# Shared-expert chunks and weight loads of an attention plus mixture-of-experts kernel placed elsewhere: other queue, other engines, other order

## What was changed

- The seven weight loads are issued from ScalarE's queue, at places of the timetable, instead of from SyncE's, where they stood between other transfers; the rounding stages get later places.
- The chunks have new steps: the first in step -3, which is new, and the last three in steps 9 to 11 instead of 33, 35 and 37. The `down` products move up as well, the last from step 41 to 28.
- The product that makes the row lists of the first round (`idx`) and the first six gathers go behind the first chunk.
- The two 16-bit parts of a chunk's hidden values, both made by GpSimd, are made by ScalarE (`hidden_first`) and VectorE (`hidden_second`) in a list entry of their own, one step behind as a rule.
- From tile 24 the gate and up product alternates between two PSUM banks, and it waits for the tile before the last instead of the last.
- Fetches begin at step 33 instead of 34, and combines follow 2 steps behind instead of 3.
- The norm behind attention subtracts the mean and multiplies in one GpSimd operation, without the shift that VectorE computed; its places and the last sequence's steps move by some units. The square roots stay on ScalarE.

```diff
 FINISH = {
-    "ct0": (0, 11), "ct1": (0, 13), "wo0": (0, 13), "wo1": (1, 1), "ln_sqrt": (1, 4), "ln_apply": (1, 6),
+    "ct0": (0, 11), "ct1": (0, 13), "wo0": (0, 13), "wo1": (1, 1), "ln_sqrt": (1, 2), "ln_apply": (1, 4),
     "xt0": (1, 12), "x_high0": (1, 14), "xt1": (2, 0), "x_high1": (3, 3), "logits": (3, 8),
 }
 FINISH_THIRD = {
-    "ct0": (0, 11), "ct1": (0, 13), "wo0": (1, 1), "wo1": (1, 1), "ln_sqrt": (1, 4), "ln_apply": (1, 6),
-    "xt0": (1, 11), "x_high0": (1, 12), "xt1": (1, 12), "logits": (2, 0), "x_high1": (2, 4),
+    "ct0": (0, 9), "ct1": (0, 10), "wo0": (0, 13), "wo1": (0, 14), "ln_sqrt": (0, 15), "ln_apply": (1, 1),
+    "xt0": (1, 10), "x_high0": (1, 12), "xt1": (1, 12), "logits": (2, 0), "x_high1": (2, 4),
 }
 LAST_FINISH = {
-    1: ("ct0", "ct1"), 2: ("wo0", "wo1"), 3: ("ln_sqrt", "ln_apply"), 5: ("xt0", "xt1"), 6: ("x_high0", "x_high1"), 7: ("logits",),
+    -1: ("ot",), 1: ("ct0", "ct1"), 2: ("wo0", "wo1"), 3: ("ln_sqrt", "ln_apply"), 6: ("xt0", "xt1"), 7: ("x_high0", "x_high1"), 8: ("logits",),
 }
...
 WEIGHTS = {
-    ("w_high", 0): ((13, 2), (13, 3)), ("w_low", 0): ((13, 4), (13, 5)), ("w_high", 1): ((13, 5),), ("w_low", 1): ((13, 7),),
-    ("w_high", 2): ((13, 7), (13, 9)), ("w_low", 2): ((13, 9), (13, 11)),
-    ("w_high", 3): ((13, 14), (14, 0)), ("w_low", 3): ((14, 1), (14, 3)),
-    ("w_high", 4): ((14, 10), (14, 12)), ("w_low", 4): ((14, 12), (14, 14)),
-    ("w_high", 5): ((15, 0), (15, 2)), ("w_low", 5): ((15, 3), (15, 5)),
+    ("w_high", 0): ((13, 8), (13, 9)), ("w_low", 0): ((13, 10), (13, 11)), ("w_high", 1): ((13, 12),), ("w_low", 1): ((13, 14),),
+    ("w_high", 2): ((13, 15), (14, 0)), ("w_low", 2): ((14, 1), (14, 3)),
+    ("w_high", 3): ((14, 5), (14, 7)), ("w_low", 3): ((14, 8), (14, 10)),
+    ("w_high", 4): ((14, 12), (14, 14)), ("w_low", 4): ((14, 14), (15, 0)),
+    ("w_high", 5): ((15, 2), (15, 4)), ("w_low", 5): ((15, 5), (15, 7)),
+}
+WEIGHT_LOADS = {
+    ("w_load", 0): (12, 10), ("w_load", 1): (12, 10), ("w_load", 2): (12, 11), ("w_load", 3): (13, 12), ("w_load", 4): (14, 4),
+    ("w_load", 5): (14, 11), ("w_load", 6): (15, 9),
 }
...
-    ("idx", 0): (18, 0),
 }
 LAST_ROUTING = {
-    8: ("centre",), 9: ("expert_exp",), 10: ("weigh",), 11: ("top0",), 12: ("top1",), 13: ("shares",), 15: ("pos",), 16: ("bases",),
-    17: ("experts",), 18: ("picked",), 19: ("slots",), 20: ("hi_hot",), 21: ("lo_hot0",), 23: ("idx",),
+    9: ("centre",), 10: ("expert_exp",), 11: ("weigh",), 12: ("top0",), 13: ("top1",), 14: ("shares",), 15: ("pos",), 16: ("bases",),
+    17: ("experts",), 18: ("picked",), 19: ("slots",), 20: ("hi_hot",), 21: ("lo_hot0",), 22: ("idx",),
 }
-DOWN_AT = {0: (3, 5, 7, 9), 1: (11, 13, 15, 17), 2: (31, 32, 34, 36), 3: (38, 39, 40, 41)}
-LATE_CHUNKS_AT = (-2, -2, -1, -1, 0, 1, 2, 3, 4, 33, 35, 37)
-FETCH_AT = range(34, 34 + NT - TILES)
-COMBINE_LAG = 3
+LEAD = 3
+CHUNKS_AT = (-3, -2, -2, -1, -1, 0, 1, 2, 3, 9, 10, 11)
+DOWN_AT = {0: (4, 5, 6, 7), 1: (8, 12, 13, 14), 2: (16, 17, 19, 20), 3: (22, 24, 26, 28)}
+GU_FROM = 24
+FETCH_AT = range(33, 33 + NT - TILES)
+COMBINE_LAG = 2
 
 
 def after_loop():
 
-    order = [("w_high", (len(WPIECES) - 1, p)) for p in range(WPIECES[-1])]
-    for k in range(-2, NR + 2):
-        order += [("w_low", (len(WPIECES) - 1, k + 2))] if k + 2 < WPIECES[-1] else []
+    order = []
+    last = len(WPIECES) - 1
+    for k in range(-LEAD, NR + 2):
+        for n, at in enumerate(CHUNKS_AT):
+            if at == k:
+                order += [("shared_gate", n), ("shared_up", n)]
+            if at == k and n > 0 and CHUNKS_AT[n - 1] >= k - 1:
+                order.append(("shared_parts", n - 1))
+            if at == k - 1 and CHUNKS_AT[n + 1:n + 2] not in ((k - 1,), (k,)):
+                order.append(("shared_parts", n))
+        p = k + LEAD
+        if p < WPIECES[last]:
+            order += [("w_high", (last, p)), ("w_low", (last, p))]
+        if k == -LEAD:
+            order += [("idx", 0)] + [("t_gather", j) for j in range(XRING)]
+        order += [(name, NG - 1 if name == "ot" else B - 1) for name in LAST_FINISH.get(k, ())]
         for kind, j in (("t_gu", k), ("t_ht", k - 1), ("t_xt", k + 2), ("t_y", k - 2)):
...
-    for (name, r), (i, u) in (PROJECTION_WEIGHTS | ROUTING).items():
+    for (name, r), (i, u) in (PROJECTION_WEIGHTS | WEIGHT_LOADS | ROUTING).items():
         put(i, u, name, r)
     for G in range(NG):
...
-    for n, places in enumerate(EARLY_AT):
-        for part, (i, u) in zip(("shared_gate", "shared_up"), places):
-            put(i, u, part, n)
-    for j in range(XRING):
-        put(18, 1, "t_gather", j)
     return table
 
 
...
 
         ps_o = banks[5]
         ps_gen = banks[6:8]
-        ps_gate, ps_up, ps_gu = banks[2], banks[3], banks[0]
+        ps_gate, ps_up = banks[2], banks[3]
         ps_ys, ps_y, ps_x, ps_h = (banks[n][:, 0:H] for n in (1, 4, 5, 6))
+
+        def gu_bank(j):
+
+            return banks[7] if j >= GU_FROM and j % 2 else banks[0]
 
...
-                if i == NG - 3:
-                    sp.wait_ge(w_low, w_count(1))
-                    load_routed(3)
-                if i == NG - 2:
-                    for w in (4, 5):
-                        sp.wait_ge(w_low, w_count(w - 2))
-                        load_routed(w)
-                if i == NG - 1:
-                    sp.wait_ge(w_low, w_count(5))
-                    sp.dma_start(w_raw[0:FH, :], wdT).then_inc(ld_w[6], 16)
...
+                    pe.wait_ge(h_ready, j - 1 if j > GU_FROM + 1 else j)
+                if j == GU_FROM + 1:
+                    after_turn(pe, TURNS[-1])
                 for c in range(HC):
                     for p, (jx, jw) in enumerate(PASSES):
-                        ins = nc.tensor.matmul(ps_gu[:, 0:GU], xg[j % 2][:, jx, c, :], wr_sb[c][:, jw, bass.ds(expert[j] * GU, GU)],
+                        ins = nc.tensor.matmul(gu_bank(j)[:, 0:GU], xg[j % 2][:, jx, c, :], wr_sb[c][:, jw, bass.ds(expert[j] * GU, GU)],
                                                start=(c == 0 and p == 0), stop=(c == HC - 1 and p == 2))
                 ins.then_inc(gu_done, 1)
 
...
-                    act.wait_ge(score_ready, (NG - 2) * UNITS)
+                    act.wait_ge(score_ready, NG * UNITS)
                 else:
                     act.wait_ge(up_taken, n)
-                if n < EARLY:
-                    nc.scalar.activation(gact[0:R, :], ps_gate[0:R, :], ACT.Tanh, scale=0.5 / WSCALE).then_inc(act_done, 1)
+                nc.scalar.activation(gact[0:R, :], ps_gate[0:R, :], ACT.Silu, scale=1.0 / WSCALE).then_inc(act_done, 1)
+
+            def hidden_first(n):
+
+                R = frows(FEATURES[n][1])
+                act.wait_ge(up_taken, n + 1)
+                nc.scalar.activation(hid[n][0:R, 0, :], hfull[n % 2][0:R, :], ACT.Copy).then_inc(hid_high, 1)
+
+            def load_weights(w):
+
+                if w == 0:
+                    for t in range(2):
+                        act.wait_ge(split3[t], HC * B)
+                    act.wait_ge(feat_ready, 2 * B)
+                    nc.scalar.dma_start(w_raw[:, 0:4 * FS].rearrange("p (c f) -> p c f", c=HC),
+                                        wguT[:, E * GU:FALL].rearrange("(c p) f -> p c f", p=P)).then_inc(ld_w[0], 16)
+                elif w == 1:
+                    act.wait_ge(ready, TURN[("kt1", B - 1)] + 1)
+                    rd = w_raw[:, WRAW[1]:WRAW[1] + NS * H].rearrange("p (f n) -> p f n", f=NS)
+                    nc.scalar.dma_start(rd[:, 0:NS - 1, :], wsdT[0:(NS - 1) * P, :].rearrange("(f p) n -> p f n", p=P)).then_inc(ld_w[1], 16)
+                    nc.scalar.dma_start(rd[0:frows(NS - 1), NS - 1, :], wsdT[(NS - 1) * P:FS, :]).then_inc(ld_w[1], 16)
+                elif w < 6:
+                    if w == 2:
+                        act.wait_ge(ready, TURN[("memory", B - 1)] + 1)
+                    else:
+                        act.wait_ge(w_low, w_count((0, 2, 3)[w - 3]))
+                    c, half = divmod(w - 2, 2)
+                    nc.scalar.dma_start(w_raw[:, WRAW[w]:WRAW[w] + 4 * GU], wguT[c * P:(c + 1) * P, half * 4 * GU:(half + 1) * 4 * GU])\
+                        .then_inc(ld_w[w], 16)
                 else:
-                    nc.scalar.activation(gact[0:R, :], ps_gate[0:R, :], ACT.Silu, scale=1.0 / WSCALE).then_inc(act_done, 1)
+                    act.wait_ge(w_low, w_count(5))
+                    nc.scalar.dma_start(w_raw[0:FH, :], wdT).then_inc(ld_w[6], 16)
 
             def expert_exp(r):
 
...
 
-            def hidden_parts(n):
-
-                R = frows(FEATURES[n][1])
-                pool.wait_ge(up_taken, n + 1)
-                nc.gpsimd.tensor_copy(hid[n][0:R, 0, :], hfull[n % 2][0:R, :]).then_inc(hid_high, 1)
-                pool.wait_ge(hid_high, n + 1)
...
-                        row = x_sb[:, b * TILES + t, :]
```

(67 more changed lines are left out.)

## What the kernel has to compute

```python
# attention block, 16 heads of 16
q, k, v = x @ Wq.T, x @ Wk.T, x @ Wv.T; q, k = rope(q), rope(k)
k_feat, q_feat = elu(k) + 1, elu(q) + 1
mem_out = (q_feat @ (k_feat.T @ v)) / (q_feat @ k_feat.sum(tokens))
attn = softmax(q @ k.T / 4) @ v
x = layernorm(x + (sigmoid(gate) * mem_out + (1 - sigmoid(gate)) * attn) @ Wo.T)
# mixture block: 8 experts of width 176, two per token, and a shared one of width 352
w, e = top_k(softmax(x @ gate_weight.T), 2); w = w / w.sum()
routed = sum_k w[k] * (silu(x @ w_gate[e[k]].T) * (x @ w_up[e[k]].T)) @ w_down[e[k]].T
shared = (silu(x @ sw_gate.T) * (x @ sw_up.T)) @ sw_down.T
x = layernorm(x + routed + shared)
```

## The kernel as it stood

| what | value |
|---|---|
| median of 3 runs | 520.91 us |
| the profiled execution's own time | 516.85 us |
| span of that execution | 514.7 us |
| PE (TensorE) busy | 442.4 us, 86% |
| DVE (VectorE) busy | 363.4 us, 71% |
| ACT (ScalarE) busy | 307.6 us, 60% |
| POOL (GpSimd) busy | 240.4 us, 47% |

### One profiled run, no edit

One profiled execution on the slowest core, in us unless ns is written; L12 is line 12 of the kernel. 1 busy time (PEld: TensorE's weight loads), 2 busy tenths in 40 slices (PEclk: granted clock), 3 DMA queues, 4 the chain that ended last, 5 costly groups with the idle time before them and its releaser, 6 DMA issues.

```text
span 514.7 us, 8881 instructions
## 1 busy us (share of the span) xinstructions
PE 442.4 (86%) x2690; PEld 237.6 (46%) x2690; DVE 363.4 (71%) x839; ACT 307.6 (60%) x629; POOL 240.4 (47%) x260
## 2 busy tenths in 40 slices
PE   5479899999999999997898888798999999997820
PEld 2225343534445535343334332355687866775610
DVE  1878988677886878987795979273446674445985
ACT  0624798588896788873775868532646455442451
POOL 6128943377154881531120430683753343378752
PEclk9859999999999999999797999799999999998965
DMA  5999090900716407129412230200223344334555
GB/s 195 113 124 288 3 120 6 123 5 12 83 32 91 77 1 91 34 41 174 150 37 79 70 86 2 70 25 31 83 76 94 101 120 111 100 99 117 138 142 182
DMA packets 37039, 45.30 MB, mean 88 GB/s; under 512 B 6155, under 2 KB 32363, under 8 KB 36907
## 3 DMA queue, kind: packets, MB, share of 16 engines
q1 hardware_dynamic: 33251, 34.51, 32.9%
q0 software_dynamic: 3744, 10.23, 8.1%
HBM read 21.72 MB, written 10.22 MB: 62 GB/s over the span
## 4 chain that ended last, share of the span: by engine, by line
PE 59%; DVE 14%; POOL 7%; DMA 6%; ACT 5%; issue 5%; SPq 3%; POOLq 0%; ACTq 0%; DVEq 0%
PE bank L812 8%; PE bank L920 8%; PE bank L855 7%; PE bank L938 7%; PE bank L777 5%; PE bank L880 5%; PE bank L828 3%; PE bank L657 3%; DMA linear<-wguT 3%; DVE mx L1635 2%; PE bank L741 2%; SPq L564 2%; PE bank L652 2%; POOL work L1209 2%; PE bank L840 2%
## 5 line engine op out<-in xcount | busy, mean ns | idle before, releaser
L1635 DVE TENSOR_REDUCE mx<-bank 128x1 f32<-128x512 f32 x256 | 164.4, 682 | 32.4 <-PE bank L920 31.7
L1136 ACT ACTIVATE probs_w<-bank 128x512 f32<-128x512 f32 x256 | 143.5, 598 | 46.8 <-PE bank L938 46.5
L920 PE MATMUL bank<-stack 96*128 96x512 bf16 x256 | 98.3, 398 | 11.8 <-DMA stack<-work 10.4
L938 PE MATMUL bank<-stack 99*128 99x512 bf16 x256 | 97.1, 389 | 13.1 <-ACT probs_w L1136 12.4
L812 PE MATMUL bank<-probs_w,v_sb 128*32 128x512 f32 x512 | 70.8, 626 | 0.0
L920 PEld LDWEIGHTS bank<-stack 96*128 96x128 bf16 x256 | 25.7, 101 | 69.6 <-DVE mx L1635 37.1
L855 PE MATMUL bank<-work,stack 128*128 x276 | 49.5, 316 | 4.5 <-DVE stack L1525 2.7
L1009 ACT ACTIVATE stack<-bank 128x176 f32<-128x176 f32 x46 | 14.6, 317 | 59.0 <-PE bank L855 59.0
L938 PEld LDWEIGHTS bank<-stack 99*128 99x128 bf16 x256 | 24.9, 99 | 52.3 <-ACT probs_w L1136 40.4
L1237 POOL CAST mpart<-mneg 16x128 bf16<-16x128 f32 x16 | 4.5, 280 | 83.0 <-DVE mneg L1311 83.0
L880 PE MATMUL bank<-probs_w,stack 88*128 x276 | 38.4, 276 | 0.9 <-DVE stack L1531 0.9
(11 more groups left out here) (184 smaller groups left out, 806.7 us busy)
## 6 DMA issues: line engine op xcount, KB each, us to landing
stack<-work SPq DMA_DIRECT2D x96, 128.0 KB, 5.6
y_rows<-stack SPq DMA_DIRECT2D x46, 128.0 KB, 2.5
linear<-wguT SPq DMA_DIRECT2D x5, 704.0 KB, 6.2
xT_sb<-xT SPq DMA_DIRECT2D x4, 512.0 KB, 7.7
x_sb<-x SPq DMA_DIRECT2D x1, 2048.0 KB, 15.6
x_rows<-x_sb SPq DMA_DIRECT2D x4, 512.0 KB, 5.4
out<-x_sb SPq DMA_DIRECT2D x16, 128.0 KB, 3.1
linear<-wdT SPq DMA_DIRECT2D x1, 1408.0 KB
```

What stands on the lines that cost most here:

```text
L920: nc.tensor.matmul(banks[max_bank(n)][:, :], qk[0:KS, 0, i % RING, h, t * P:(t + 1) * P], qk[0:KS, 1, i % RING, h, :], start=True, stop=Tr ...
L938: nc.tensor.matmul(banks[bank][:, :], qk[0:KS + 3, 1, j % RING, h, t * P:(t + 1) * P], qk[0:KS + 3, 0, j % RING, h, :], start=True, stop=T ...
L1136: nc.scalar.activation(probs[:, n % 8, :], banks[score_bank(n)][:, :], ACT.Exp, scale=SCALE)\
L1635: nc.vector.tensor_reduce(mx[:, i % 2, h * TILES + t:h * TILES + t + 1], banks[max_bank(n)][:, :], AX_X, ALU.max)\
```

## Forecast, written ahead of the run

TensorE was taken to bound the kernel up to about 450 us, then GpSimd's fetches and VectorE's combines. First fetch 447 plus 14 minus 13, near 448; plus 59 gives 507 against 514.7, or 513 us, range 504 to 520.

## Timing with the edit

Change in run time: +1.3%.

The changed kernel is slower: 526.6 us median (525.96 to 527.39, 4 runs) against 520.12 us (517.9 to 521.43, 4 runs), a ratio of 1.013 with a 95% interval of 1.0089 to 1.017. Its profiled execution took 527.39 us, with a span of 525.5 us.

The account below looks back on a forecast made before the run.

Parts of the forecast that it names:

- forecast gain of 8 us: Whole kernel: 507 us against 514.7, about 8 us less, or 513 us; chance of faster 0.78.
- a stall near 267 us: In the loop: a stall of 4.33 us on a weight transfer and reduced TensorE clock after it, removed for 5 us.
- three kinds of gaps: Ahead of the first fetch: weight-transfer stall 5 us, loop's end 4 us, tile steps without fillers 4 us; 13 in all.
- hiding the list product behind the first chunk: At the loop's end: a chunk of 2.76 us fills the waits of list product, weight rounding and first chunk; 4 us.
- the tail: From the first fetch on: fetches and combines bound it, about 40 us, then 19 us to the end; 59 us.
- three chunks and six down products in front of the first fetch: Moved ahead of step 33, at 2.76 us a chunk and 0.98 us a product: 14 us in front of the first fetch.
- filled steps: In 417 to 440 us: spreading fillers and a second bank give 0.3 us for some 12 steps, 4 us.
- the fetch's earlier step: First fetch: earlier step and no wait for a chunk's parts move it from about 453 to 447 us.
- The rival that was named for a slower kernel: Ahead of the first fetch: gaps give back only 3 of 13 us, fetch ten us later, about 523 us; slower 0.10.

## Looking back

### Why the prediction was wrong

**The main cause is the slower form of a GpSimd operation, which was not in the forecast at all.** The change rewrote the norm behind attention on GpSimd from multiply, add to subtract, multiply, and saved VectorE one small operation. The forecast put this at nothing and gave no reason. It takes 1.21 us instead of 0.55 us for 128 rows of 256 elements, 2.6 us more for each sequence, in a place where the row maxima of a group wait behind it. With the old form put back and all else of the change kept, the kernel took 519.3 us instead of 526.6 us; with the new form alone in the kernel before, it took 527.2 us instead of 519.7 us. Both say about 7 us, the whole of the measured loss (526.6 against 520.1 us). Why the forecast gain of 8 us is missing too is another matter, told below under the weight loads and the gaps.

**How 2.6 us become 7.** With the rest of the change, the delay pushed the 4 KB transfers of the row maxima from 287.5 us to 291.7 us, and the last of them behind a weight load of 1408 KB, issued at 292.5 us by another engine. It took 9.0 us, TensorE stood still for 3.7 us and then ran at a granted clock of 0.76. When the load was issued well behind the transfers and the slow form kept, the kernel took 521.8 us, so 4 to 5 of the 7 us are this collision; the rest was not taken apart. In this kernel and five variants the last small transfer went out between 0.2 us ahead of such a load and 2.6 us behind it, and it took 8.7 to 10.2 us each time; sent 2.2 us ahead of the load, with the old form, it took 1.8 us. Moving the load by 11 units only changed which group it hit (524.5 us). The Trainium skill, "DMA: Bandwidth & Descriptors", section "Queues, rings and completion order", says that the queues of SyncE and ScalarE share the same 16 DMA engines, which take turns between them packet by packet, and that a transfer's semaphore increment lands only after every earlier write of its engine, across the queues. If only the first acted, a small transfer should wait for about a packet; by the second it waits for the writes ahead of it, and the measured 9.0 us fit that better, though the one sent 0.2 us ahead of the load took 8.7 us as well. No run here separates the two.

**The gain of the weight loads was real, but in another place.** The forecast took 5 us for a stall near 267 us. Nothing came back there: from the middle of group 13 of the loop's 16 to the start of group 15 the kernel before took 26.2 us, the changed kernel 27.9 us, and that with the norm's form and places put back 28.0 us. The gain is in the wait at 236 to 252 us, which the forecast did not count: the kernel before had TensorE busy 10.2 of 16 us there, as ScalarE waited 5.9 us for a load that SyncE issued only after twelve other transfers. From the start of group 13 to half a group later it took 16.1 us before and 7.7 us after. This is what the load's issue from the other queue and the later place of the rounding behind it give together; they were not tried apart. Nothing of it reached the end, because the changed kernel arrived there 8.7 us late.

For this the norm's form or its places are each enough. The places put the square root of the first two sequences, with two table loads of 1.2 and 1.3 us, ahead of the output's eviction and the next exponentials on ScalarE. The form alone, in the kernel before, cost 6.8 us by group 13; with the old form and the new places it was 7.2 us (0.9 of them there already in group 1). With both put back (the places for the first two sequences) it was 0.8 us, and the kernel took 515.7 us against 519.6 us, faster by 0.9%. That is 4 us, about half of the 8 us that were forecast for the whole change. The places alone put back, with the slow form kept, gave nothing (526.3 us), as the collision grew to a wait of 6.1 us. The two costs hide each other, so they don't add up.

**How much the gaps gave back.** The forecast put the first fetch at 453 - 6 + 14 us, less 13 us from three kinds of gaps. It came at 464.4 us in the changed kernel, so in these terms the gaps gave back less than nothing; at 456.0 us with the old form, which is 5 of the 13 us; and at 453.7 us with form and places put back, 7 of the 13 us. The trace of the kernel before ran 3 us faster than its median, so these counts can be up to 3 us low; even so, without the norm's two costs the sum was too high.

**The end of the loop.** The forecast took 4 us from hiding the list product behind the first chunk. From the middle of group 15 to the first expert tile (tile 0) the kernel with the old form took 52.2 us against 52.7 us before, with one more chunk of 2.6 us ahead of tile 0: about 3 us, nearly the size forecast, though no run has this part of the change alone. In the changed kernel it took 59.6 us; the wait for the transfer above and the lower clock behind it lie in this stretch.

**The moved chunks and the tail.** The forecast paid 14 us for three chunks and six down products in front of the first fetch, took 4 us back from filled steps and 6 us for the fetch's earlier step. Between tile 0 and tile 30 stand two of these chunks and eight down products more than before, 13.4 us at the forecast's prices; the changed kernel lost 9.3 us there (7.7 us late at the first, 17.0 us at the other), so the 4 us fit. From tile 30 to the first fetch it then took 9.8 us instead of 15.6 us, so the 6 us fit too. The forecast said that fetches and combines bound the tail. From the first fetch to the end of the span it took 61.1 us, where 59 had been forecast and 61.5 us were measured before: right within 2 us. The chain that ended last does run over GpSimd's fetches from 467 to 491 us. So the place of the first fetch decides. It was forecast at 448 us and came at 464.4 us, and all but about 2.5 us of that error were there by tile 0.

**The rival that was named for a slower kernel** (gaps give back little, time about 523 us) described the fetch, which came 11 us late, but not the reason. The gap at group 13 did give back 8 us; two costs that the rival did not name had taken them ahead of it.

### What to carry to other kernels

Price every rewritten instruction by a measured row of the same form on the same engine, above all on GpSimd, where two instructions of the same shape differed by a factor of 2.2; an edit that saves VectorE one small operation can double GpSimd's. A small transfer on which TensorE waits must be issued clearly ahead of a bulk load on any queue, since another queue did not protect it; place the load by where the small ones are in the trace, and look again after any edit that moves either by some us. When two costs lie ahead of the same wait, taking away one of them may show nothing, so put suspects back together, too.

### What the runs showed of the hardware that was not expected

- GpSimd's operation with two scalars a row, 128 x 256 float32: 554 ns as multiply, add, and 1210 ns as subtract, multiply; with both scalars from the same tile still 1222 ns.
- The last of three row transfers of 4 KB, sent from 0.2 us ahead of a 1408 KB load of another queue to 2.6 us behind it: 8.7 to 10.2 us in six kernels, against a median of 1.7 us from issue to landing between 225 and 310 us in the kernel before; TensorE idle 2.7 to 6.1 us for them. In the kernel before, where loads and row transfers share one queue, three of them sent at 240.9 us behind such loads took 6.7 to 7.5 us.
- A switch of ScalarE to the square root and back to the exponentials costs two table loads of 1.2 to 1.3 us, and the next operation follows each within 0.1 us.
- The kernel before took from 514.7 to 522.0 us in 16 executions, so differences under 2 us, as between 519.3 and 519.7 us, say nothing.
